# Writing the high f16 part of the Gelu outputs on ScalarE instead of VectorE in an eight-core transformer tower

**Profiler page.** One profiled execution on the slowest core, in us unless ns is written; L12 is line 12 of the kernel. 1 busy time (PEld: TensorE's weight loads), 2 busy tenths in 40 slices (PEclk: granted clock), 3 DMA queues, 4 the chain that ended last, 5 costly groups with the idle time before them and its releaser, 6 DMA issues.

```text
span 277.5 us, 5585 instructions; the slowest of 8 cores (275.5 to 277.5 us)
## 1 busy us (share of the span) xinstructions
PE 257.7 (93%) x1946; PEld 127.0 (46%) x1946; DVE 216.9 (78%) x552; ACT 152.7 (55%) x215; POOL 143.8 (52%) x272
## 2 busy tenths in 40 slices
PE   7999799989999999999999999999999969789982
PEld 7877412222542432443353345425445634567652
DVE  1888777776779977888979899796858998997675
ACT  2143158777746956756987545767732582124540
POOL 6519921699683166473230966510168615564544
PEclk9999979999999999999999999999999999999997
DMA  6810432132120022130031022000000000000000
GB/s 166 230 58 0 95 80 57 30 80 48 24 57 3 0 58 61 41 73 3 1 73 43 1 61 58 0 2 2 2 1 1 2 1 2 19 1 19 2 21 19
DMA packets 11763, 10.39 MB, mean 37 GB/s; under 512 B 4344, under 2 KB 10936, under 8 KB 11608
## 3 DMA queue, kind: packets, MB, share of 16 engines
q1 hardware_dynamic: 11608, 9.84, 14.6%
q10 hardware_dynamic: 128, 0.20, 0.4%
HBM read 3.12 MB, written 0.52 MB: 13 GB/s over the span
## 4 chain that ended last, share of the span: by engine, by line
PE 64%; DVE 11%; ACT 6%; POOL 5%; DMA 5%; issue 3%; SPq 3%; ACTq 0%; POOLq 0%; DVEq 0%
PE g_bank L1338 25%; PE c_bank L1518 19%; PE s_bank L1502 10%; PE m_bank L1338 5%; DMA attn_in<-attn_pack 2%; PE s_bank L1360 2%; ACT L892 1%; POOL k_one L671 1%; DMA k_twice<-z_all 1%; ACT hid L892 1%; POOL z_all L754 1%; DVE part_sum L1166 1%; DVE att_t L1000 1%; ACT probs L871 1%; PE g_bank L1432 1%
## 5 line engine op out<-in xcount | busy, mean ns | idle before, releaser
L1143 DVE TENSOR_REDUCE shift<-m_bank 128x2 f16<-128x1020 f32 x64 | 78.1, 1220 | 24.0 <-PE m_bank L1338 23.6
L871 ACT ACTIVATE probs<-s_bank,exp_scale 128x1024 f32<-128x1024 f32 x64 | 71.2, 1113 | 43.6 <-PE s_bank L1502 43.3
L1518 PE MATMUL c_bank<-probs,xn 128*64 128x512 f32 (+1 forms) x256 | 66.2, 618 | 0.0
L736 POOL TENSOR_TENSOR ln_r<-ln_var,minus_half 128x4 f32<-128x4 f32 x16 | 17.0, 1065 | 39.4 <-DVE ln_var L1083 39.4
L754 POOL TENSOR_TENSOR z_all<-z_whole,z_all 128x512 f16<-128x512 f32 x16 | 18.4, 1163 | 28.7 <-ACT z_whole L848 28.6
L1502 PE MATMUL s_bank<-q_both,k_twice 64*128 64x512 f16 x128 | 25.1, 388 | 2.3 <-DMA k_one<-z_all 1.2
L1518 PEld LDWEIGHTS c_bank<-probs,xn 128*64 128x64 f32 (+1 forms) x256 | 14.4, 136 | 26.5 <-issue 24.4
L1360 PE MATMUL s_bank<-idb 128*128 128x128 bf16 x345 | 24.3, 227 | 1.6 <-POOL idb L646 1.6
L1502 PE MATMUL s_bank<-q_shift,k_one 64*128 64x512 f16 x128 | 24.7, 382 | 0.0
L760 POOL TENSOR_TENSOR y_tmp<-y_tmp 128x256 f32<-128x256 f32 x14 | 10.4, 741 | 27.6 <-DVE y_tmp L1213 27.6
L1360 PEld LDWEIGHTS s_bank<-idb 128*128 128x128 bf16 x345 | 21.4, 102 | 4.7 <-issue 2.1
(11 more groups left out here) (246 smaller groups left out, 505.7 us busy)
## 6 DMA issues: line engine op xcount, KB each, us to landing
q_both<-z_all SPq DMA_DIRECT2D x16, 128.0 KB, 2.4
k_twice<-z_all SPq DMA_DIRECT2D x16, 128.0 KB, 2.4
wide<-wide_pack SPq DMA_DIRECT2D x1, 1164.0 KB
x_in<-x SPq DMA_DIRECT2D x4, 256.0 KB, 7.4
q_shift<-z_all SPq DMA_DIRECT2D x16, 64.0 KB, 2.1
k_one<-z_all SPq DMA_DIRECT2D x16, 64.0 KB, 2.0
w_raw<-lin_pack SPq DMA_DIRECT2D x1, 400.0 KB
out<-out_sb SPq DMA_DIRECT2D x4, 96.0 KB
```

Of the source, the lines that this page charges most:

```text
L736: g.tensor_tensor(ln[which - 1]["r"][:], ln[which - 1]["var"][:], minus_half[:], ALU.pow).then_inc(factor_ready[which].sem, 1)
L871: a.activation(probs[m % PROBS][:], s_pair[:], ACT.Exp, scale=exp_scale[:, of:of + 1]).then_inc(probs_ready.sem, 1)
L1143: v.tensor_reduce(shift[p % 2][:, 0:2 * NB].rearrange("p (s t) -> p s t", s=2)[:, :, t], m_pair[:, :, 0:T], axis=AX, op=ALU.max, negate=Tr ...
L1518: last = t_.matmul(c_bank[s * D:(s + 1) * D, :], xn1[b % 2][0:keys, j, :], probs[q % PROBS][0:keys, s, :], start=j == 0, stop=j == NB - 1, ...
```

**Old kernel.**

- time, median of 3 runs: 279.85 us (279.79 to 280.83)
- profiled execution: its own time, span of the slowest core: 279.35 us, 277.5 us
- spans of the eight cores: 275.5 to 277.5 us
- TensorE busy: 257.7 us (93%)
- VectorE busy: 216.9 us (78%)
- ScalarE busy: 152.7 us (55%)
- GpSimd busy: 143.8 us (52%)
- chain that ended last, shares: PE 64%, DVE 11%, ACT 6%, POOL 5%, DMA 5%, issue 3%
- Gelu on ScalarE, 8 times: 0.774 us each
- high part on VectorE, 8 times: 0.484 us each
- low part on VectorE, 8 times: 0.752 us each

**Computes.**

```python
def _L0_ffn_ref(x, W1, b1, Wg, bg, Wd, bd):
    xf = x.reshape(-1, 64)
    H = jax.nn.gelu(xf @ W1 + b1, approximate=False)          # 256 hidden units
    probs = jax.nn.softmax(H @ Wg + bg, axis=-1)              # 8 experts
    assign = jnp.argmax(probs, axis=-1)
    out = jnp.zeros_like(xf)
    for e in range(8):
        y = H @ Wd[e] + bd[e]
        out = out + jnp.where((assign == e)[:, None], probs[:, e:e + 1] * y, 0.0)
    return out

h = _L0_tok_ref(x, ...)                                  # convolution
h = h + _L0_attn_ref(_layernorm(h), Q, K, VO)            # 8-head softmax attention
h = h + _L0_ffn_ref(_layernorm(h), W1, b1, Wg, bg, Wd, bd)
h = h + _L1_attn_ref(_layernorm(h), ...)                 # causal relu attention
h = h + _L1_ffn_ref(_layernorm(h), ...)                  # top-2 of 6 experts
```

**Patch.** ScalarE, behind both Gelus of a sequence, reads `hid` back from SBUF and writes the high part, scaled, with two more activations of the Copy function; VectorE only computes the low part. The wait for a free pair of parts moves with the first writer. The step tables of all engines stay as they are.

```diff
@@ ScalarE, def hidden(b, k)
                     a.activation(hid[:, m, :], bank("hid", b, m)[:], ACT.Gelu,
                                  bias=b1_c[:, m:m + 1], scale=hid_scale[:, 0:1]).then_inc(hidden_in.sem, 1)
+                if b >= 2:
+
+                    act.wait_ge(experts0_ready.sem, experts0_ready.at(b - 2, NB - 1))
+                for m in range(HB):
+                    act.wait_ge(hidden_in.sem, hidden_in.at(b, m))
+                    a.activation(hid_parts[b % 2][0][:, m, :], hid[:, m, :], ACT.Copy, scale=hid_down[:, 0:1]).then_inc(hidden_high.sem, 1)
@@ VectorE, def split_hidden(b, k)
                 high, low = hid_parts[b % 2]
-                if b >= 2:
-
-                    dve.wait_ge(experts0_ready.sem, experts0_ready.at(b - 2, NB - 1))
                 for m in range(HB):
-                    dve.wait_ge(hidden_in.sem, hidden_in.at(b, m))
-                    v.tensor_scalar(high[:, m, :], hid[:, m, :], hid_down[:, 0:1], None, ALU.mult).then_inc(hidden_high.sem, 1)
                     dve.wait_ge(hidden_high.sem, hidden_high.at(b, m))
                     v.scalar_tensor_tensor(out=low[:, m, :], in0=hid[:, m, :], scalar=hid_down[:, 0:1], in1=high[:, m, :],
                                            op0=ALU.mult, op1=ALU.subtract).then_inc(hidden_split.sem, 1)
```

**Effect.** Run time went up by 1.3%.

The changed kernel takes 284.61 us against 279.84 us (medians). The ratio to the kernel before is 1.0134, 95% interval 1.0072 to 1.0196, so about 3.75 us (279.84 x 0.0134) slower; measured a second time beside the last experiment it was 1.0142 (1.0095 to 1.0188). The forecast was 281.8 us with a range up to 282.9 us: right in direction, too small in size.

What follows compares the result with a forecast made beforehand. The prediction took the chain of waits, 64% on TensorE but passing through ScalarE at the change, to bound the kernel. It summed 279.85 + 0.96 + 0.05 + 0.96 = 281.8 us, range 280.5 to 282.9.

Steps and rivals of the forecast that it cites:

- Two copies cost ScalarE 0.96 us each time.: Behind the Gelus on ScalarE: a copy takes 0.60 us, the next starts 0.48 us later, no table load; about 0.96 us.
- Sequence 0: TensorE starts 0.96 us later and nothing gives it back.: The xt copy behind the Gelus, and TensorE with it, starts later; TensorE is dense afterwards: +0.96 us.
- the rival: VectorE's freed time and small waits absorb sequence 0's late start, keep-warm matmuls part of the late delay: about 280.4 us; within 0.5%: 0.30.
- Sequence 1: +0: Between its Gelus and the next scores TensorE has over a microsecond of attention work queued, so no delay: +0.
- sequence 2: +0.05: The chain runs through the second low part, which ends some 0.05 us later: +0.05 us.
- Sequence 3: +0.96: Both copies come ahead of the table load and e_t evictions that free the gate matmuls' bank: +0.96 us.
- VectorE's saved 3.9 us lie off the chain.: VectorE's saved multiplications, 3.9 us, bring nothing because it waits for ScalarE where the change acts.
- The sum ends at 281.8 us.: Whole kernel: 279.85 us plus 0.96, 0.05 and 0.96 us gives 281.8 us.

Runs made afterwards that it cites:

- the last experiment: The changed kernel plus products that nobody reads, filling TensorE's longer waits in sequences 0 and 3: 282.54 us, ratio 1.0090 to the kernel before.

**Why the direction was right and the size wrong.**

The forecast was +1.97 us (281.8 us); measured was a ratio of 1.0134 (1.0072 to 1.0196), some 3.75 us, or 283.6 us. **The main cause is ScalarE's queue: the two copies stand ahead of the step that TensorE waits for, behind the Gelus of sequences 0 and 3.** They delay every core by about 2.3 us. On top of that TensorE's clock falls on some cores, behind the longer wait of sequence 0 and near the last Gelus, which takes the slowest core up to about 2 us further.

- *Two copies cost ScalarE 0.96 us each time.* Mis-sized: 1.21 us. The price was taken from a copy that reads a PSUM bank with a constant scale (0.594 us, the next one 0.48 us behind). The new ones read SBUF with a scale per partition and take 0.714 us, 0.61 us apart. With the three delays below (1.1, 0.16 and 1.02 us) the time lost without the clock is 2.3 us for the forecast 1.97.
- *Sequence 0: TensorE starts 0.96 us later and nothing gives it back.* The mechanism held, but for about 0.1 us. TensorE's wait for xt grew from 0.20 to 1.42 us, and the distance from these Gelus to those of sequence 1 grew from 50.5 to 51.6 us on the cores with a full clock. So the rival, that VectorE's freed time and small waits absorb the late start, didn't come true.
- *Sequence 1: +0; sequence 2: +0.05.* Right in kind, and the second too small by 0.1 us: from the Gelus of sequence 2 to its gate matmuls it is 3.56 us for 3.40. A copy takes 0.71 us and not the 0.60 of the forecast, which is most of it. With the copies in these two sequences alone the kernel took 280.17 against 280.06 us, ratio 1.0011 (0.9997 to 1.0025).
- *Sequence 3: +0.96, through the table load and the e_t eviction (ScalarE's copy of the experts' products out of the bank that the gate matmuls need).* The mechanism held: 1.02 us, from 3.88 to 4.90 us between Gelus and gate matmuls.
- *VectorE's saved 3.9 us lie off the chain.* Right. When VectorE kept both parts and ScalarE made the copies into a tile nobody reads, the kernel took 283.65 us, ratio 1.0129 (1.0110 to 1.0148), the same as the change. So neither the relief of VectorE nor the later start of the low part counts for more than the 0.1 us or so of sequence 2.
- *The sum ends at 281.8 us.* **This is the step that failed: it took TensorE at its full clock on all eight cores.** In the changed kernel matmuls of 512 columns start 0.43 us apart for some 3.4 us behind the 1.42 us wait on the slowest core, 0.21 us apart elsewhere; the granted clock of the 4 us around them reads 0.57, which is 1.2 GHz for most of that stretch instead of 2.4. That alone puts 1.6 us on sequence 0 (53.2 for 51.6 us). A fall near the last Gelus puts 0.3 to 0.6 us on the way to the gate matmuls (5.2 to 5.5 for 4.90 us), or 1.5 to 1.7 us on the way from them to the end (51.5 to 51.7 for 50.0 us). In two profiled executions of the change it fell on 1 and 4 of 8 cores in sequence 0, and on 4 and 6 of 8 in sequence 3; in the one of the kernel before on none. The time is the slowest core's, so a fall on one core is enough. The forecast counted no such fall and gave no reason for leaving it out. The Trainium skill, "TensorE: Matmul & The Clock Gate", section "What's actually happening", says that a gate passes half or all of the clock's pulses by how busy the array has been; its section "Wait — 56ns, not 53.3ns?" gives start distances of 426.7 and 215.7 ns for 512 columns at the two levels. The traces agree with these distances: 0.43 and 0.21 us.

Is the clock a cause, or does it only accompany the delay? That was tried by filling TensorE's waits in both places with products nobody reads, without taking any delay away. All falls in both places vanished on all eight cores, the stretch from the first Gelu to the end came to 187.6 to 187.8 us everywhere (185.3 to 185.7 before, up to 190.0 in the change), and the time fell from 283.71 us (ratio 1.0142) to 282.54 us (1.0090, 1.0059 to 1.0122), which is where the bare delay of 2.3 us puts it (0.8%). The intervals of the two times overlap, so the difference of 1.2 us is given by the clocks and traces more surely than by the times: over nine executions of the change 22 of 72 cores have a mean clock of 0.984 or less, over six of the filled kernel none of 48 has less than 0.987. The range of the forecast, to 282.9 us, would have held the filled kernel.

Three things stay open.

- What brings on most of the falls near the last Gelus. Of 17 falls there, in one execution each of the change, its repeat and the kernel with the copies into an unread tile, 14 began 0.4 to 1.4 us behind the start of the Gelus, before the copies of sequence 3 hold back anything on TensorE, around a wait of 0.99 us that the kernel before has as well. So the wait that these copies lengthen, 0.54 to 1.56 us ahead of the gate matmuls, can explain only the other 3. Why the 14 came, and none of them on the 8 cores of the kernel before, isn't shown. The filling shortened the wait of 0.99 us too (to 0.21 us), so it shows that the waits matter, not that each fall comes from the part the change added.
- The falls are not strictly bound to the copies right there: with the copies in sequences 1 and 2 alone, one core of eight fell at 223 us, where its instructions are those of before.
- With the copies in sequence 0 alone the loss was 3.4 us and in sequence 3 alone 2.6 us, but with all copies 3.75 us and not 6. Part of it can be read from the traces: all ten cores on which the clock fell in sequence 0 had their second fall ahead of the last gate matmuls, where it costs 0.3 to 0.6 us, since the wait that the copies make there shrinks in return (from 1.56 to 0.54 us on the slowest core of the change), and none of them had the fall behind these matmuls that costs 1.6 us. What the kernel with the copies in sequence 0 alone lost in each place isn't shown.

**What to carry to other kernels.**

Moving work to a less busy engine (ScalarE at 55%, VectorE at 78%) is priced by what stands behind it in that engine's queue, not by the busy shares: the same copies cost 0 and 0.16 us in two sequences and over 1 us each in the two others. Where such a move lengthens a wait of TensorE, here from 0.2 to 1.4 us, allow for the clock as well, and for the slowest of all cores: one of the eight is enough. If the wait can't be avoided, products that nobody reads, put into a bank that is free already, kept the clock up here without costing time.

**What was not expected of the hardware.**

- A Copy on ScalarE of 128x512 from SBUF to f16 with a scale per partition took 0.714 us, one from PSUM with a constant scale 0.594 us. These lines are the groups of the changed kernel:

```profile
L843 ACT ACTIVATE z_all<-g_bank 128x512 f16<-128x512 f32 x16 | 9.5, 594 | 2.4 <-PE g_bank L1339 2.3
...
L952 ACT ACTIVATE e_t<-g_bank,wide 128x512 f32<-128x512 f32 x8 | 5.5, 687 | 7.7 <-PE g_bank L1339 7.7
...
L899 ACT ACTIVATE hid_hi<-hid,hid_down 128x512 f16<-128x512 f32 x8 | 5.3, 714 | 0.0
```

  The e_t line reads PSUM too, but with a bias per partition, and takes 0.687 us. So most of the 0.12 us may be the operand per partition and little of it SBUF; this was not tried alone, and the e_t line applies Relu where the other two apply Copy. The Trainium skill, "VectorE: DVE Perf Modes", section "The TRN2 errata — SBUF-src ops pay a fixed extra latency per instruction", has 224 + 512 cycles for ScalarE from SBUF and 172 + 512 from PSUM, at 1.2 GHz 0.613 and 0.570 us, an estimate from that page: the order agrees, the gap here is 0.12 and not 0.04 us.
- A TensorE wait of 1.42 us was followed by some 3.4 us at the 1.2 GHz clock on 1, 4 and 5 of 8 cores in three executions; the other cores ran the same instructions with no fall there. It cost 1.5 to 1.6 us each time.
